# The first batch of a fused attention kernel: normalised in two halves on VectorE, with narrower waits at the start

### What is the reference?

```python
def reference(x, Wq, bq, Wk, bk, Wv, bv, proj, kernel, bias, a, b):      # x: (4, 1024, 128); 16 heads of 64
    xn = layernorm(x)
    q, k, v = (einsum('bse,hde->bhsd', xn, W) + c for W, c in ((Wq, bq), (Wk, bk), (Wv, bv)))
    scores = where(causal, -inf, einsum('bhsd,bhtd->bhst', q, k) / 8)
    z = einsum('bhst,bhtd->bhsd', softmax(scores) / 8, v)
    s = z.reshape(4, 1024, 1024) @ proj
    g = silu(xn @ quantize_int4(kernel) + bias + (xn @ a) @ b)
    return x + s * g
```

### What does the change do?

The first batch's `x` is loaded by two DMAs with one semaphore each; the second is issued behind the weights of pair 0. Its statistics and its normalisation come in two halves of four tiles (`stats0`, `norm0`), the normalisation on VectorE; GpSimd keeps the power. The blanket waits of ScalarE and VectorE for the biases go, and stand at the first `qk`, the first `qk_lo` and `v_bound`. The loads of the biases stand ahead of those of weight pair 1. For unit 0 and head 0, the first four maxima are transposed, negated and sent by themselves (`maxT0`, `neg_max0`), and scores 0 to 2 wait for that row alone. The lists of steps of the first units are ordered anew; parts of the tables that only shift numbers are left out below.

```diff
@@ -118,32 +118,35 @@
...
-    "pe": [(-60.48, "w", 0, 0), (-42.56, "v_bound", 0, 0), (-45.47, "xT", 0, 0), (-35.49, "xT", 0, 1),
...
-    "act": [(-91.55, "w", 0, 0), (-55.7, "xT", 0, 0), (-31.3, "xT", 0, 1), (-21.72, "wv", 0, 0),
...
-    "dve": [(-56.01, "stats", 0, 0), (-44.61, "w", 0, 0), (-53.34, "v_bound", 0, 0), (-29.97, "xT", 0, 0),
...
-    "pool": [(-32.77, "norm", 0, 0), (76.04, "norm", 0, 1), (226.93, "norm", 0, 2), (383.88, "norm", 0, 3),
...
+    "pe": [(-81.42, "w", 0, 0), (-50.19, "v_bound", 0, 0), (-82.68, "xT", 0, 0), (-38.87, "xT", 0, 1),
...
+        (396.69, "xT", 0, 7), (-7.44, "maxT0", 0, 0)],
+    "act": [(-89.08, "w", 0, 0), (-108.2, "xT", 0, 0), (-85.59, "xT", 0, 1), (-60.33, "wv", 0, 0),
...
+    "dve": [(-126.41, "stats0", 0, 0), (-122.25, "stats0", 0, 1), (-40.36, "w", 0, 0), (-60.69, "v_bound", 0, 0),
+        (-38.04, "xT", 0, 0), (-38.04, "xT", 0, 1), (-27.28, "v_bound", 0, 1), (-37.02, "wv", 0, 0),
...
+        (397.78, "xT", 0, 7), (-104.36, "norm0", 0, 0), (-61.84, "norm0", 0, 1), (-9.3, "neg_max0", 0, 0)],
+    "pool": [(65.55, "norm", 0, 1), (226.93, "norm", 0, 2), (383.88, "norm", 0, 3), (-88.68, "stats0", 0, 0),
+        (-84.63, "stats0", 0, 1), (64.96, "stats", 0, 1), (222.42, "stats", 0, 2), (364.25, "stats", 0, 3)],
...
+        (48.61, "w", 5, 0), (121.33, "w", 6, 0), (153.3, "w", 7, 0), (-40.94, "neg_max0", 0, 0)],
...
@@ -168,7 +171,7 @@
 
 
 TURN_BANKS = 4
-READ_BY = {"qk": ("dve", "qk_lo"), "v": ("dve", "v2"), "max": ("dve", "max"), "maxT": ("dve", "neg_max"), "zT": ("act", "zT_copy"),
+READ_BY = {"qk": ("dve", "qk_lo"), "v": ("dve", "v2"), "max": ("dve", "max"), "maxT": ("dve", "neg_max"), "maxT0": ("dve", "neg_max0"), "zT": ("act", "zT_copy"),
            "proj": ("dve", "out"), "w": ("dve", "w"), "wv": ("dve", "wv"), "gate": ("dve", "g_y"), "xT": ("dve", "xT"),
            "gk": ("dve", "gk"), "v_bound": ("dve", "v_bound")}
 READ_AT = {(engine, *step[1:]): step[0] for engine in ("dve", "act") for step in PROGRAM[engine]}
@@ -233,6 +236,7 @@
         mx = sb("mx", [P, 2, T])
         mx_half = sb("mx_half", [P, 2, 4, 2])
         neg_max = sb("neg_max", [T, 2, P], F32R)
+        neg_max0 = sb("neg_max0", [4, P], F32R)
         rden = sb("rden", [P, 2, 4])
         causal = sb("causal", [P, HALF])
         ident = sb("ident", [P, P])
@@ -345,9 +349,10 @@
                 item(kind, u, n)
 
 
+        x_first = [ctx.enter_context(nc.semaphore(f"x_first{n}")) for n in range(2)]
         s_x = [ctx.enter_context(nc.semaphore(f"x_loaded{b}")) for b in range(B)]
         w_loaded = [ctx.enter_context(nc.semaphore(f"w_loaded{par}")) for par in range(2)]
-        names = ("consts_loaded", "pj_loaded", "gw_loaded", "ident_zero", "ident_ready", "causal_ready", "ones_ready", "pow_ready", "var_eps_done",
+        names = ("b_loaded", "bv_loaded", "first_row", "first_maxT", "first_neg_max", "pj_loaded", "gw_loaded", "ident_zero", "ident_ready", "causal_ready", "ones_ready", "pow_ready", "var_eps_done",
                  "fixed_ready", "stats_done", "mv_done", "rstd_done", "xn_done",
                  "kmax_ready", "kmax_row_ready", "wv_loaded", "v_max_ready", "v_scaled", "gw_step", "gw_ready", "max_seen", "probs_seen",)
         s = {n: ctx.enter_context(nc.semaphore(n)) for n in names}
@@ -357,7 +362,7 @@
 
         @block.sync
         def _(sp):
-            sp.dma_start(x_sb[:, 0:T, :], x_t[:, 0:T, :]).then_inc(s_x[0], 16)
+            sp.dma_start(x_sb[:, 0:T // 2, :], x_t[:, 0:T // 2, :]).then_inc(x_first[0], 16)
 
             def load_pair(pair):
 
@@ -366,11 +371,12 @@
                                  ).then_inc(w_loaded[pair % 2], 16)
 
             load_pair(0)
+            sp.dma_start(x_sb[:, T // 2:T, :], x_t[:, T // 2:T, :]).then_inc(x_first[1], 16)
+            sp.dma_start(b_all[:, 0, :], b_cols[0], allow_slow_non_contiguous=True).then_inc(s["b_loaded"], 16)
+            sp.dma_start(b_all[:, 1, :], b_cols[1], allow_slow_non_contiguous=True).then_inc(s["b_loaded"], 16)
+            for c in range(2):
+                sp.dma_start(bv_col[c * D:(c + 1) * D, :], bv_cols, allow_slow_non_contiguous=True).then_inc(s["bv_loaded"], 16)
             load_pair(1)
-            sp.dma_start(b_all[:, 0, :], b_cols[0], allow_slow_non_contiguous=True).then_inc(s["consts_loaded"], 16)
-            sp.dma_start(b_all[:, 1, :], b_cols[1], allow_slow_non_contiguous=True).then_inc(s["consts_loaded"], 16)
-            for c in range(2):
-                sp.dma_start(bv_col[c * D:(c + 1) * D, :], bv_cols, allow_slow_non_contiguous=True).then_inc(s["consts_loaded"], 16)
             sp.dma_start(wv_all[:, :, :], w_rows[2].rearrange("(c p) e -> p c e", p=P)).then_inc(s["wv_loaded"], 16)
             sp.dma_start(x_sb[:, T:2 * T, :], x_t[:, T:2 * T, :]).then_inc(s_x[1], 16)
             for to, what in ((kw, kern), (la, lora_a), (lb, lora_b), (g_bias, bias.rearrange("(a p) -> a p", a=1).partition_broadcast(P))):
@@ -387,6 +393,14 @@
 
                     wait(sp, hi_ready, u, 8)
                     inc(sp.dma_start(KB[0:D, par, :, :].bitcast(F32), KA[0:D, par, :, :].bitcast(F32)), kB_filled)
+                elif kind == "neg_max0":
+
+                    sp.wait_ge(s["first_neg_max"], 1)
+                    sp.dma_start(QB[D:D + 1, 0, 0, 0:HALF].bitcast(F32), neg_max0[:, :].bitcast(F32)).then_inc(s["first_row"], 16)
+                elif kind == "neg_max" and (u, n) == (0, 0):
+
+                    wait(sp, neg_max_ready, u, n + 1)
+                    inc(sp.dma_start(QB[D:D + 1, 0, 0, HALF:S].bitcast(F32), neg_max[4:T, 0, :].bitcast(F32)), max_row[n])
                 elif kind == "neg_max":
 
                     wait(sp, neg_max_ready, u, n + 1)
@@ -455,16 +469,19 @@
                                            op=ALU.add), out_ready)
                 elif kind == "norm":
 
-                    if n == 0:
-                        pool.wait_ge(s_x[0], 16)
-                    pool.wait_ge(s["rstd_done"], n + 1)
+                    pool.wait_ge(s["rstd_done"], n + 2)
                     for t in range(n * T, (n + 1) * T):
                         pool.tensor_scalar(xn[:, t % T, :], x_sb[:, t % (2 * T), :], mv[:, t, 0:1], mv[:, t, 1:2],
                                            ALU.subtract, ALU.mult).then_inc(s["xn_done"], 1)
+                elif kind == "stats0":
+
+                    var = mv[:, n * 4:n * 4 + 4, 1]
+                    pool.wait_ge(s["var_eps_done"], n + 1)
+                    pool.tensor_tensor(out=var, in0=var, in1=minus_half[:, 0:4], op=ALU.pow).then_inc(s["rstd_done"], 1)
                 elif kind == "stats":
 
                     var = mv[:, n * T:(n + 1) * T, 1]
-                    pool.wait_ge(s["var_eps_done"], n + 1)
+                    pool.wait_ge(s["var_eps_done"], n + 2)
                     pool.tensor_tensor(out=var, in0=var, in1=minus_half, op=ALU.pow).then_inc(s["rstd_done"], 1)
                 elif kind == "score" and n % NPC in MASKED:
 
@@ -481,8 +498,6 @@
 
         @block.scalar
         def _(act):
-            act.wait_ge(s["consts_loaded"], 64)
-
             def item(kind, u, n):
                 turn, par = (kind, u, n), u % 2
                 if kind == "score":
@@ -513,6 +528,8 @@
                 elif kind == "qk":
 
                     which, half = n // 2, n % 2
+                    if u == 0 and n == 0:
+                        act.wait_ge(s["b_loaded"], 32)
                     wait(act, turn_ready[kind], u, n + 1)
                     for h in range(2):
                         dst = (QA, KA)[which][0:D, par, h, half * HALF:(half + 1) * HALF]
@@ -641,6 +658,22 @@
                     dve.wait_ge(s["mv_done"], (n + 1) * T)
                     nc.vector.tensor_scalar(mv[:, n * T:(n + 1) * T, 1], mv[:, n * T:(n + 1) * T, 1], EPS, None,
                                             ALU.add).then_inc(s["var_eps_done"], 1)
+                elif kind == "stats0":
+
+                    dve.wait_ge(x_first[n], 16)
+                    for t in range(n * 4, n * 4 + 4):
+                        nc.vector.bn_stats(stats[:, t, :], x_sb[:, t, :]).then_inc(s["stats_done"], 1)
+                    for t in range(n * 4, n * 4 + 4):
+                        dve.wait_ge(s["stats_done"], t + 1)
+                        nc.vector.bn_aggr(mv[:, t, :], stats[:, t, :]).then_inc(s["mv_done"], 1)
+                    dve.wait_ge(s["mv_done"], n * 4 + 4)
+                    nc.vector.tensor_scalar(mv[:, n * 4:n * 4 + 4, 1], mv[:, n * 4:n * 4 + 4, 1], EPS, None,
+                                            ALU.add).then_inc(s["var_eps_done"], 1)
+                elif kind == "norm0":
+                    dve.wait_ge(s["rstd_done"], n + 1)
+                    for t in range(n * 4, n * 4 + 4):
+                        nc.vector.tensor_scalar(xn[:, t, :], x_sb[:, t, :], mv[:, t, 0:1], mv[:, t, 1:2],
+                                                ALU.subtract, ALU.mult).then_inc(s["xn_done"], 1)
                 elif kind == "kmax":
```

(32 more changed lines are left out.)

### Where does the old version spend its time?

How to read it: one execution, slowest core, us unless ns; L and a number is a source line. 1 busy time by engine, 2 the same in 40 slices (tenths; PEclk the granted TensorE clock), 3 DMA queues, 4 the chain that set the end, 5 groups by cost and what they waited for, 6 DMA issues and landing times.

```text
span 1013.3 us, 31504 instructions
## 1 busy us (share of the span) xinstructions
PE 969.0 (96%) x11553; PEld 813.3 (80%) x11553; DVE 820.2 (81%) x2186; ACT 897.3 (89%) x1779; POOL 873.2 (86%) x1202
## 2 busy tenths in 40 slices
PE   2899998999999998999999999999999999999996
PEld 2578887888888886888888888788888888888875
DVE  4888896888888896888888897788888888888861
ACT  2589997999999997999999999899999999999984
POOL 4078899888989889999888899988898988899996
PEclk9799999999999999999999999999999999999998
DMA  4222211222121222121222212122211122222110
GB/s 105 43 49 43 49 32 25 51 52 46 28 42 26 67 47 45 23 46 26 47 46 46 51 39 46 25 47 46 46 29 41 31 41 47 46 47 46 28 23 6
DMA packets 24073, 42.29 MB, mean 42 GB/s; under 512 B 6752, under 2 KB 19824, under 8 KB 19824
## 3 DMA queue, kind: packets, MB, share of 16 engines
q1 hardware_dynamic: 23920, 40.28, 19.0%
HBM read 4.36 MB, written 2.10 MB: 6 GB/s over the span
## 4 chain that ended last, share of the span: by engine, by line
PE 84%; POOL 7%; DVE 4%; issue 3%; DMA 1%; ACT 1%; SPq 0%; POOLq 0%; ACTq 0%; DVEq 0%
PE bank L806 21%; PE bank L825 14%; PE bank L775 14%; PE bank L776 12%; PE bank L860 5%; PE bank L753 5%; PE bank L754 4%; PE bank L755 4%; POOL p_lo L435 4%; PE bank L854 2%; POOL xn L462 2%; DVE bank L606 1%; DVE KA L670 1%; PE bank L848 1%; POOL probs L476 0%
## 5 line engine op out<-in xcount | busy, mean ns | idle before, releaser
L435 POOL TENSOR_TENSOR p_lo<-probs,p_hi 128x512 f16<-128x512 f32 (+1 forms) x640 | 672.4, 1067 | 24.6 <-ACT p_hi L504 22.2
L493 ACT ACTIVATE probs<-bank 128x512 f32<-128x512 f32 (+1 forms) x640 | 346.1, 551 | 49.6 <-PE bank L776 30.8
L504 ACT ACTIVATE p_hi<-probs 128x512 f16<-128x512 f32 (+1 forms) x640 | 356.6, 582 | 8.0 <-POOL probs L476 6.8
L806 PEld LDWEIGHTS bank<-V,p_hi 128*128 128x128 f16 x5120 | 246.5, 98 | 85.6 <-issue 63.9
L806 PE MATMUL bank<-V,p_hi 128*128 128x65 f16 (+1 forms) x5120 | 293.9, 195 | 2.6 <-POOL p_lo L435 2.5
L606 DVE CUSTOM_DVE_ANT_0 bank<-bank,causal 128x128 f32<-128x128 f32 (+3 forms) x512 | 252.1, 497 | 41.7 <-PE bank L825 16.6
L775 PE MATMUL bank<-QA,KA 128*128 128x512 f32 (+3 forms) x768 | 280.6, 374 | 2.4 <-ACT probs L493 1.7
L806 PE MATMUL bank<-V,p_lo 128*128 128x65 f16 x2560 | 276.4, 194 | 0.0
L825 PE MATMUL bank<-KA,QA 128*128 128x512 f32 (+3 forms) x768 | 264.7, 372 | 9.8 <-DVE out_sb L715 3.9
L776 PE MATMUL bank<-QB,KB 65*128 65x512 f32 (+3 forms) x768 | 267.4, 348 | 0.0
L806 PEld LDWEIGHTS bank<-V,p_lo 128*128 128x128 f16 x2560 | 236.7, 98 | 0.0
(11 more groups left out here) (101 smaller groups left out, 1033.0 us busy)
## 6 DMA issues: line engine op xcount, KB each, us to landing
QA<-QA SPq DMA_DIRECT2D x32, 512.0 KB, 4.2
KB<-KA SPq DMA_DIRECT2D x32, 512.0 KB, 4.5
x_sb<-in_L_attn_x_dram SPq DMA_DIRECT2D x4, 512.0 KB, 5.9
out_dram<-out_sb SPq DMA_DIRECT2D x32, 64.0 KB, 4.2
QB<-neg_max SPq DMA_DIRECT2D x64, 4.0 KB
w_nat<-in_L_attn_Wq_dram SPq DMA_DIRECT2D x8, 64.0 KB, 3.5
w_nat<-in_L_attn_Wk_dram SPq DMA_DIRECT2D x8, 64.0 KB, 3.1
wv_all<-in_L_attn_Wv_dram SPq DMA_DIRECT2D x1, 512.0 KB, 5.0
```

Source lines behind the costliest of these rows:

```text
L435: inc(pool.tensor_tensor(out=p_lo[:, n % PART_SLOTS, P:P + cols], in0=probs[:, n % SLOTS, 0:cols], in1=p_hi[:, n % PART_SLOTS, P:P + cols] ...
L493: inc(nc.scalar.activation(probs[:, n % SLOTS, 0:cols], score_ps[n % 2][:, 0:cols], ACT.Exp, scale=1.0 / SCALE), probs_ready)
L504: inc(nc.scalar.activation(p_hi[:, n % PART_SLOTS, P:P + cols], probs[:, n % SLOTS, 0:cols], ACT.Copy), p_hi_ready)
L806: last = mm(dst if v.shape[-1] == D + 1 else dst[:, 0:D], p, v, start=first, stop=x == len(products) - 1 and (j == i or j == i + 1), skip_ ...
```

### How long did it take before?

| what | before |
| --- | --- |
| median of 3 runs | 1016.0 us (1014.91 to 1017.63) |
| the profiled execution's own time | 1014.98 us |
| its span in the trace | 1013.3 us |
| mean granted clock of TensorE | 0.985 |
| busy in the span: TensorE, ScalarE, GpSimd, VectorE | 969.0, 897.3, 873.2, 820.2 us |
| first row maximum of VectorE starts | 31.26 us |
| first score matmul starts | 44.81 us |

### What did the forecast say?

TensorE, busy nearly all the time from about 45 us, was taken as the bound, its work there unchanged. An earlier first Q matmul (5.8 us) plus the first four maxima (0.2 us) gave 1010.0 us, range 1005.0 to 1013.5 us.

### What happened to the run time?

Run time went down by 0.77%.

| | before | changed |
| --- | --- | --- |
| median | 1015.5 us (4 runs, 1014.91 to 1017.63) | 1007.6 us (4 runs, 1007.52 to 1009.46) |
| ratio, with its 95% interval | | 0.9923 [0.9904, 0.9942] |
| the profiled execution's own time | 1014.98 us | 1009.46 us |
| its span | 1013.3 us | 1007.7 us |

The change makes the kernel faster, by 7.9 us or 0.77%; the interval puts the gain between 0.58% and 0.96%. The profiled execution of the changed kernel is its longest one, so the two traces differ by 5.5 us only.

What follows compares the result with a forecast made beforehand.

Steps and rivals of the forecast that it cites:

- The chain before the first Q product: Bias load, statistics and normalisation up to the first Q matmul: 3.8 us and 4.5 us less, together 8.3 us.
- the wait for the V weights: Ahead of the second `xT`: `wv_all` at about 12.1 us, V bound's transpose at 13.8, first Q matmul at 16.4 us.
- The 5.8 us: Start of the first Q matmul: at 16.4 us and not at 22.16, so 5.8 us earlier.
- The price of eight tiles on VectorE: Normalisation of the first batch: about 1.7 us by the rate of the statistics, not 6.24 us, so 4.5 us less.
- every microsecond at the first Q product arrives: From the first unit's start to the end: each microsecond of earlier start reaches the end, 5.8 us in all.
- all but the lead-in: Beyond the earlier first Q matmul: only the separate transpose of the first four maxima, at most 1 us, counted as 0.2.
- the start's maxima on VectorE and the slow clock: From 30 to 40 us: VectorE busy 4.67 and 4.70 of 5 us, TensorE's clock at 0.52 and 0.50; that work stays.
- the loss feared from it: Clock left at 0.50 for some 18 us more of dense work: loses about 9 us, 1019 us; slower had chance 0.04.
- The sum of 6.0 us: Whole kernel: 5.8 us at the first Q matmul plus 0.2 us for the first four maxima, giving 1010.0 us.

### Why was the prediction right, and where not?

**The main cause.** The changed kernel took 1007.6 us against 1015.5, because the start is shorter. Without the wait for all biases VectorE begins the first batch's statistics at 5.30 us and not at 9.05, and eight tiles are normalised in 2.34 us on VectorE instead of 6.24 on GpSimd. With these two parts undone the ratio to the kernel before rose from 0.9923 to 0.9958, and with the whole change but the old order of the steps the kernel was already 0.60% faster (ratio 0.9940 [0.9920, 0.9959]; the whole change 0.9923 [0.9904, 0.9942]). In the traces the first score starts at 40.41 us instead of 44.81, and from there on TensorE is busy nearly all the time. The output product of unit 1, called output 1 here, is 7.0 us earlier, that of unit 3 (output 3) is 5.1, and the span is 5.6 us shorter. In the traces the order of the steps is the smaller part: 0.9 us at output 3 with the new order alone, and 0.6 us between the whole change with and without it. The ratios are less clear. The kernel before with the new order alone was 0.39% faster [0.26%, 0.53%], which is half of the whole gain, while the whole change without the new order gains 0.17% less, and that difference isn't clear of noise. How much the order is worth in the time stays open.

**The chain before the first Q product** was forecast to start at 5.3 us, to be 8.3 us shorter by itself, to be held by the wait for the V weights, and to reach the first Q product at 16.4 us. The statistics started at 5.30 us, and the first Q product at 16.35, held by the V weights. That it came out to 0.1 us is in part luck: `wv_all` was there at 12.5 us and not at 12.1, and from the transpose behind its reductions to the first Q product 2.15 us passed and not 2.6. The 5.8 us were also counted from the chain's 22.16 us; in one and the same view the product starts 5.5 us earlier. The price of eight tiles on VectorE, taken from another operation, was low by 0.6 us (1.7 against 2.34), which cost nothing, as VectorE stood idle behind them for 2.29 us. With the normalisation put back on GpSimd alone the first Q product came at 17.38 us, with the waits of VectorE and ScalarE for all biases put back alone at 17.67, with both at 20.91: two parts of 3.9 and 3.7 us are worth 1.0 and 1.3 us apart and 4.6 us together.

**GpSimd against VectorE.** The same eight tiles took 6.24 us on GpSimd and 2.34 us on VectorE, a factor of 2.7. The Trainium skill, "GPSIMD Engine Reference", section Engine selection, advises VectorE for elementwise work on a tile and calls GpSimd about half as fast for operations of two tensors, near line rate for those of one. The direction agrees; for this operation of one tensor and two scalars of each partition the trace has the larger gap, and the measurement decides.

**What failed: that every microsecond at the first Q product arrives.** The forecast carried 5.8 us from there to the end. The traces have 5.5 us at the first Q product and 4.4 us at the first score. And when the V bound (the largest V weight, from which V's scale is made) and the V weights' transposes were put behind the first two Q products, the first Q product came 4.0 us earlier and the first score 0.3 us: 1008.4 us, ratio 0.9935 [0.9911, 0.9959], no gain over the changed kernel. Three products of V stand ahead of the first of K, and in seven kernels with the new order 21.1 to 22.4 us passed from the first V product to the first score. The V weights held the first Q product as forecast, but in the new order the first score follows the V products, which they hold too. In the kernel with the later V bound the granted clock was also down for longer in the start (10.2 us at 1.2 GHz, 6.8 in the changed one), which may have taken a part of its 4.0 us. How far the work of VectorE behind them (4.84 of 5 us busy from 25 to 30 us) would allow an earlier first score was not tried.

**What was sized too low: all but the lead-in, at 0.2 us.** The 0.2 us stood for the first four maxima, which are transposed and sent to the first scores by themselves. Taking that separate row away left 1007.7 us, ratio 0.9927 [0.9900, 0.9955]: it brings nothing that can be seen, so the small number for it was right. But the new order was not priced at all. It puts two more V products ahead of the first score, where TensorE has gaps (2.36 of 5 us busy from 25 to 30 us). From the first score to output 1 pass 74.0 to 75.1 us in the seven kernels with the new order, and 76.7 us in the kernel before and in the whole change with the old order. In the windows of the start in which the granted clock is below 1.00, TensorE also spent 6.8 us at 1.2 GHz instead of 13.6; what that gave is not measured by itself, and with 6.8 us in the old order too it isn't the order's gain. The forecast had the start's maxima on VectorE and the slow clock stay as they are; VectorE's share did from 30 to 35 us (4.71 of 5 us, 4.67 before) and fell from 35 to 40 (4.00, 4.70 before), the clock's did not stay, and the loss feared from it didn't come.

So the misses pulled in opposite directions: less reached the first score than was forecast (4.4 us), 2.6 us more were gained by output 1, and 1.9 of them were lost again by output 3. The sum of 6.0 us stood against 5.6 us between the spans of the two traces and 7.9 us between the medians, with 1007.6 us inside the range. The 5.6 us are near the forecast because these errors cancel. Of the 7.9 us some 2.4 stand in no trace: the profiled executions took 1014.98 and 1009.46 us, near the shortest of the one kernel and the longest of the other.

**Open.** From output 1 to output 3 the changed kernel gives back 1.9 us (67.2 us against 65.3 before), and with the old order it doesn't (65.3 us). The new tables put the normalisation of the second batch earlier in GpSimd's list: it starts at 140.57 us in the changed kernel, 163.24 before and 158.66 with the old order. The next output product waits for GpSimd's later steps: from output 1 to output 2 (that of unit 2) pass 35.3 us in the changed kernel and 30.2 in those two, from output 2 to output 3 then 32.0 against 35.1. TensorE idles there, and its clock is down for 6.9 us instead of 3.4. With nearly the same matmuls from output 1 to output 3, TensorE is busy for 62.3 to 62.9 us in the five kernels with 6.8 or 6.9 us at 1.2 GHz there, and for 61.6 to 61.9 us in the four with 3.4. This fits a loss by the early normalisation, but no run moved it by itself. Neither the halves, the split load nor the order of the loads was taken back by itself. The single times of the kernel before range from 1012.5 to 1018.8 us, and no trace here shows where its longer runs lose their time.

### What carries over to other kernels?

When two chains meet at one wait, price each against the other one: the gain of shortening one of them ends where the other begins, and parts that look worthless alone (1.0 and 1.3 us) can be worth 4.6 us together. Follow a gain to the first instruction of the stage that is busy all the time, not to the first product of the chain: in a list that no step passes, a step that waits holds all behind it, whatever else is ready. And a diff that also moves steps within lists has a second effect, to be priced by counting the work that stands ahead of the first step of the busy stage.

### What did the runs show of the hardware?

The time for which the granted clock was down in the start, counted from the windows below 1.00, changed with the kernel: 13.6 us before, 10.2 us with the new order alone (windows 0.83, 0.50 and 0.65) and with the V bound put behind the first two Q products, 6.8 us with the whole change, in the new order and in the old one. Each is one trace, with nearly the same work of TensorE up to the first score, so the length is no fixed cost of a start; what sets it is not settled here, and no run measured what it costs by itself. A granted clock of 1.00 in a window doesn't show that matmuls run at that pace. In the kernel before the second and third matmul of the first Q product start 0.43 us apart in a window that reads 1.00 (22.38 and 22.81 us), as such matmuls do in a window at 0.50 (38.50 and 38.93 us with the new order alone), and from 24.01 us on they start 0.23 us apart: look at the starts of single matmuls beside the clock.

The same `tensor_scalar` on eight tiles of 128x128 f32 took 6.24 us on GpSimd and 2.34 us on VectorE.
